# Cross attention with a second, turned score product instead of transposed probabilities

**Profiler page.** How to read it: one execution, slowest core, us unless ns; L and a number is a source line. 1 busy time by engine, 2 the same in 40 slices (tenths; PEclk the granted TensorE clock), 3 DMA queues, 4 the chain that set the end, 5 groups by cost and what they waited for, 6 DMA issues and landing times. The chain is left out here.

```text
span 1885.3 us, 39159 instructions
## 1 busy us (share of the span) xinstructions
PE 1683.7 (89%) x10116; PEld 1020.2 (54%) x10117; DVE 1343.9 (71%) x3881; ACT 1033.2 (55%) x2063; POOL 591.7 (31%) x702
## 2 busy tenths in 40 slices
PE   4875899999969979999999999958689999999998
PEld 2543455555546655555565566547545455555554
DVE  3665777777627769899899999834455488888884
ACT  1233576676735569899999999924332122222221
POOL 2011122222225411133123213045357255555541
PEclk9997799999989989999999999988789999999999
DMA  3999456555357672334433332257622233333334
GB/s 120 251 273 254 93 104 113 101 103 111 59 164 241 223 214 65 85 67 102 103 90 80 93 95 65 62 178 249 200 78 86 85 51 56 56 56 56 56 50 123
DMA packets 357199, 221.83 MB, mean 118 GB/s; under 512 B 219189, under 2 KB 332734, under 8 KB 357054
## 3 DMA queue, kind: packets, MB, share of 16 engines
q1 hardware_dynamic: 327302, 152.78, 32.1%
q0 software_dynamic: 28032, 66.61, 15.3%
q10 hardware_dynamic: 1792, 1.57, 0.3%
HBM read 142.82 MB, written 80.81 MB: 119 GB/s over the span
## 5 line engine op out<-in xcount | busy, mean ns | idle before, releaser
L747 DVE CUSTOM_DVE_ANT_0 xa_neg<-xa_sc,kx_bias 128x512 f32<-128x512 f32 x512 | 337.1, 687 | 54.2 <-PE xa_sc L702 46.4
L794 ACT ACTIVATE xa_prob<-xa_neg,xa_nmax 128x512 f32<-128x512 f32 x512 | 352.6, 723 | 23.1 <-DVE xa_nmax L747 19.7
L712 PE MATMUL xa_ptp<-k_ident,xa_prob 128*128 128x128 f32 x2048 | 314.3, 276 | 3.0 <-ACT xa_prob L794 1.9
L712 PEld LDWEIGHTS xa_ptp<-k_ident,xa_prob 128*128 128x128 f32 x2048 | 251.4, 142 | 65.8 <-issue 20.6
L1067 DVE CUSTOM_DVE_ANT_0 sa_neg<-sa_sc,kf_causal 128x128 f32<-128x128 f32 (+3 forms) x512 | 231.8, 488 | 73.9 <-PE sa_sc L989 66.0
L2012 PE MATMUL ff_hp<-xk_w,ff_xgT 128*128 x576 | 259.1, 592 | 0.0
L1102 ACT ACTIVATE sa_pT<-sa_ring 128x512 f32<-128x512 f32 (+3 forms) x512 | 201.2, 444 | 101.8 <-PE sa_ring L1028 93.1
L702 PE MATMUL xa_sc<-hx_ks,hx_qs 96*128 96x512 bf16 x512 | 198.8, 389 | 18.5 <-DMA hx_ks<-scratch_parts 11.0
L780 ACT COPY xa_pT<-xa_ptp 128x512 f32<-128x512 f32 x320 | 183.6, 574 | 0.0
L989 PE MATMUL sa_sc<-hs_ks,hs_qs 96*128 96x128 bf16 (+3 forms) x512 | 154.7, 314 | 9.4 <-PEq L80 7.5
L2012 PEld LDWEIGHTS ff_hp<-xk_w,ff_xgT 128*128 128x128 f32 x576 | 103.8, 190 | 103.3 <-issue 103.3
(11 more groups left out here) (242 smaller groups left out, 2921.3 us busy)
## 6 DMA issues: line engine op xcount, KB each, us to landing
scratch_qkv<-ps_qkv SPq DMA_DIRECT2D x32, 384.0 KB, 3.4
scratch_parts<-ps_parts POOLq DMA_DIRECT2D x28, 384.0 KB, 4.0
scratch_parts<-pc_parts POOLq DMA_DIRECT2D x28, 384.0 KB, 2.7
ps_src<-scratch_qkv SPq DMA_DIRECT2D x64, 128.0 KB, 4.3
kx_mask<-in_mask_Bx1xSxS_ik_dram SPq DMA_DIRECT2D x8, 1024.0 KB, 5.6
rt_raw<-in_L_ffn_w_dram SPq DMA_DIRECT2D x16, 512.0 KB, 5.6
hx_qs<-scratch_parts SPq DMA_DIRECT2D x32, 192.0 KB, 2.9
hx_qs<-scratch_parts SPq DMA_DIRECT2D x96, 64.0 KB, 2.7
```

The lines of the kernel that those rows point to most:

```text
L712: last = nc.tensor.transpose(ptp[:, i % NPT, kt * P:(kt + 1) * P], prob[:, i % NP_, kt * P:(kt + 1) * P], k["ident"][:])
L747: nc.vector.tensor_tensor_reduce(out=neg[:, j % NA], in0=sc[:, bank_of(j)], in1=bias[:, t], scale=-1.0, scalar=HUGE, op0=ALU.add, op1=ALU. ...
L794: nc.scalar.activation(prob[:, j % NP_], neg[:, j % NA], ACT.Exp, bias=nmax[:, j % NM:j % NM + 1], scale=-1.0).then_inc(prob_done, 1)
```

**Old kernel.**

- median of 3 executions: 1879.51 us (1877.71 to 1880.4)
- the profiled execution's own time: 1886.85 us
- its span in the trace: 1885.3 us
- granted TensorE clock, mean: 0.961
- PE busy over the span: 1683.7 us (89%)
- DVE busy: 1343.9 us (71%)
- ACT busy: 1033.2 us (55%)
- POOL busy: 591.7 us (31%)

**Computes.**

```python
Q, K, V = heads(query, Wq, bq), heads(key, Wk, bk), heads(value, Wv, bv)
scores = jnp.einsum('bhqd,bhkd->bhqk', Q, K) / jnp.sqrt(jnp.float32(D))     # D = 16
scores = scores + adj[None, None, :, :]
scores = jnp.where(mask == 0, jnp.float32(-jnp.inf), scores)
weights = jax.nn.softmax(scores, axis=-1)
out = jnp.einsum('bhqk,bhkd->bhqd', weights, V)
```

**Change tried.** The probabilities are no longer turned. As before PE makes the scores and DVE takes the negated row minimum, now only for the minimum's sake. POOL splits a quad's 4 x 512 minima into three bf16 parts, PE turns them into rows, DVE copies those to SBUF, and three DMAs put them as rows 96 to 98 beside the queries' stack, where the keys' stack holds ones. 32 units later a second product, with keys and queries exchanged, makes the scores already turned (keys on partitions, 512 queries along a row) minus the maximum, and adds them onto a PSUM bank that holds the turned bias. The exponential reads this bank and writes pT. The bank is filled ("seeded") for three key tiles of four by a copy from a turned bias kept in SBUF (on ACT; on DVE for the last units of all), and for the fourth, as for the first head of a batch, by four transposes on PE. PV comes one quad later, ACT's copy of acc moves to DVE, and the stacks of queries and keys have four slots instead of two.

```diff
-        NSC, NPT, NA, NP_, NM = 3, 4, 4, 8, UNITS
-        PV_AT = (8, 10, 13, 2)
-        KEEP_AT, TURN_AT, NORM_AT = 2, 4, 5
+        NSC, NST, DEPTH, NC = 3, 4, NS * HD, NPART
+        PV_AT, LAST = (1, 4, 7, 10), 3
+        MAX_AT, KEEP_AT, LEAD = 6, 11, 2
...
+        def by_engine(i):
+            iq, h, kt = unit(i)
+            return kt < TT - 1 and not (iq == 0 and h == 0)
+        def kept(i):
+            iq, h, kt = unit(i)
+            return kt < TT - 1 and iq == 0 and h == 0
+        def late(i):
+            return i >= UNITS - 2 * QU + LEAD
...
             # SyncE
+            def put_rows(sp, b, q):
+                slot = (q - 1) % NQUAD
+                sp.wait_ge(mrow_done, b * NQUAD + q)
+                for part in range(NC):
+                    sp.dma_start(qs[DEPTH + part:DEPTH + part + 1, slot].rearrange("o h s -> o (h s)"),
+                                 mrow[part * QUAD:(part + 1) * QUAD]).then_inc(m_in, 16)
...
             # GpSimd, split_max
+                    then(nc.gpsimd.tensor_copy(mp(0), wide(nmax[:, q])))
+                    then(nc.gpsimd.tensor_tensor(wide(mrest[:]), wide(nmax[:, q]), mp(0), ALU.subtract))
+                    then(nc.gpsimd.tensor_copy(mp(1), wide(mrest[:])))
+                    then(nc.gpsimd.tensor_tensor(wide(mrest2[:]), wide(mrest[:]), mp(1), ALU.subtract))
+                    then(nc.gpsimd.tensor_scalar(alive[:, q], nmax[:, q], -FILL / 2, None, ALU.is_lt))
+                    nc.gpsimd.tensor_copy(mp(2), wide(mrest2[:])).then_inc(mparts_done, 1)
...
             # TensorE
-                        for kt in range(S // P):
-                            last = nc.tensor.transpose(ptp[:, i % NPT, kt * P:(kt + 1) * P],
-                                                       prob[:, i % NP_, kt * P:(kt + 1) * P], k["ident"][:])
-                        last.then_inc(turned, 1)
+                    i = j - 2 * QU
+                    n = i + 1
+                    if exists(n, first) and not by_engine(n):
...
+                        for tq in range(TT):
+                            block_ = bias[:, tq, nt * P:(nt + 1) * P] if nq == 0 else bias2[:, tq]
+                            last = nc.tensor.matmul(bank(n)[:, tq * P:(tq + 1) * P], block_, k["ident"][:],
+                                                    start=tq == 0, stop=tq == TT - 1, is_transpose=True)
...
+                    if jj == MAX_AT and mq is not None:
...
+                        for t_ in range(TT):
+                            last = nc.tensor.matmul(max_rows[0:NC * QUAD, t_ * P:(t_ + 1) * P],
+                                                    mparts[:, t_].rearrange("p c h -> p (c h)"), k["identb"][:],
+                                                    start=True, stop=True)
...
+                        nc.tensor.matmul(bank(i), ks[:, iq, h, kt * P:(kt + 1) * P], qs[:, iq, h], start=False, stop=True,
+                                         skip_group_check=True).then_inc(st_done, 1)
...
             # VectorE, after the score's reduction
+                    if j >= UNITS and exists(n, first) and by_engine(n):
+                        dve.wait_ge(exp_done, b * UNITS + n - NST + 1)
+                        dve.wait_ge(bt_done, B * (TT - 1))
+                        nc.vector.tensor_copy(bank(n), biasT[:, unit(n)[2]]).then_inc(seeded_d, 1)
...
             # ScalarE
-                        nc.scalar.activation(prob[:, j % NP_], neg[:, j % NA], ACT.Exp,
-                                             bias=nmax[:, j % NM:j % NM + 1], scale=-1.0).then_inc(prob_done, 1)
+                    i = j - 2 * QU
+                    n = i + LEAD
+                    if j < UNITS and exists(n, first) and by_engine(n):
+                        act.wait_ge(exp_done, b * UNITS + n - NST + 1)
+                        act.wait_ge(bt_done, (b + n // UNITS) * (TT - 1) + unit(n)[2] + 1)
+                        nc.scalar.copy(bank(n), biasT[:, unit(n)[2]]).then_inc(seeded_a, 1)
...
+                    if exists(i, first):
+                        iq, h, kt = unit(i)
...
+                        act.wait_ge(st_done, b * UNITS + i + 1)
+                        nc.scalar.activation(pT[:, iq % 2, h, kt], bank(i), ACT.Exp).then_inc(exp_done, 1)
```

More of the change, by code:

```diff
@@ L579, in attention_cross @@
         s.sems += held["scope"].sems
[L580 to L609, removed]
+        (sc_done, neg_done, m_step, mparts_done, mp_done, mrow_done, m_in, bt_turned, bt_done, seeded_a, seeded_d,
+         st_done, exp_done, pv_done, oT_done, oturned, den_done, inv_done, rsum_done, o_done) = (s.sem(n) for n in (
+            "sc_done", "neg_done", "m_step", "mparts_done", "mp_done", "mrow_done", "m_in", "bt_turned", "bt_done",
+            "seeded_a", "seeded_d", "st_done", "exp_done", "pv_done", "oT_done", "oturned", "den_done", "inv_done",
+            "rsum_done", "o_done"))
@@ new lines, in place_of, with unit, bank @@
+        def place_of(jj):
+            return (jj + (jj >= MAX_AT)) % NSC
+        assert (QU + 2) % NSC == 0 and QU % NST == 0
+        max_rows, turned_o = sc[:, MAX_AT % NSC], sc[:, (QU + 1) % NSC]
+        def unit(i):
+            u = i % UNITS
+            return u // QU, u % QU // TT, u % TT
+        def bank(i):
+            return st[:, i % NST]
+        def by_engine(i):
[4 more added lines that the diff above has]
+            return kt < TT - 1 and iq == 0 and h == 0
@@ new lines, in attention_cross, with engine_seeds, late_seeds, exists @@
+        PER_BATCH = sum(by_engine(i) for i in range(UNITS))
+        def engine_seeds(b, i):
+            return (b + i // UNITS) * PER_BATCH + sum(by_engine(n) for n in range(i % UNITS + 1))
+        def late(i):
+            return i >= UNITS - 2 * QU + LEAD
+        def late_seeds(i):
+            return sum(by_engine(n) and late(n) for n in range(i + 1))
+        def exists(i, first):
+            return i < UNITS and not (first and i < 0)
+        def lagging(q, n, first):
+            return q - n if q - n < NQUAD and not (first and q < n) else None
@@ L614, in run @@
                 emit(eng, 0, range(UNITS), True)
-                with eng.Fori(1, B) as b:
+                emit(eng, 1, range(UNITS), False)
+                with eng.Fori(2, B) as b:
                     emit(eng, b, range(UNITS), False)
-                emit(eng, B - 1, range(UNITS, UNITS + 2 * QU), False)
+                emit(eng, B - 1, range(UNITS, UNITS + (LAST + 1) * QU), False)
             return run
@@ L652, in _, with next_v, ahead @@
             def _(sp):
-                loads(sp, 0, True)
-                load_shared_biases(sp)
-                with sp.Fori(1, B - 1) as b:
-                    loads(sp, b, False)
-                loads(sp, B - 1, False, last=True)
+                def next_v(b, q):
+                    sp.wait_ge(pv_done, b * NQUAD + q - 3)
+                    load_cross_v(sp, scratch, held, b if q >= 2 else b - 1, (q - 2) % NQUAD)
+                def ahead(b, q, first=False, last=False):
+                    if not (first and q == 0):
+                        put_rows(sp, b, q)
+                    if not first:
+                        next_v(b, q)
+                    if not (last and q >= 2):
+                        if not (first and q < 2):
+                            sp.wait_ge(st_done, b * UNITS + (q - 1) * QU)
+                        load_cross(sp, scratch, held, b if q < 2 else b + 1, (q + 2) % NQUAD)
+                    if q == 1:
+                        if not last:
+                            if not first:
+                                sp.wait_ge(fill_done, b * TT)
+                            sp.dma_start(mask[:], batch_mask(w, b + 1)).then_inc(mask_in, 16)
+                        load_biases(sp, b)
+                for q in range(NQUAD):
+                    ahead(0, q, first=True)
+                load_shared_biases(sp)
+                for q in range(NQUAD):
+                    ahead(1, q)
+                with sp.Fori(2, B - 1) as b:
+                    for q in range(NQUAD):
+                        ahead(b, q)
+                for q in range(NQUAD):
+                    ahead(B - 1, q, last=True)
+                put_rows(sp, B - 1, NQUAD)
+                for q in range(2):
+                    next_v(B, q)
                 sp.wait_ge(bias_in, (NE + 1) * 3 * 16)
@@ L661, in _, with store, split_max, then @@
             def _(pool):
+                def store(b, q):
+                    wait_apart(pool, k, o_done, b * NQUAD + q + 1)
+                    pool.dma_start(orows[bass.ds(b, 1), q].rearrange("o p t f -> (o p) t f"),
+                                   o[:, q % 2].rearrange("p (t h) e -> p t (h e)", t=TT)).then_inc(o_out[q % 2], 16)
+                def split_max(b, q):
+                    first = isinstance(b, int) and b == 0
+                    n = [0]
+                    def then(ins):
+                        n[0] += 1
+                        ins.then_inc(m_step, 1)
```

(162 more changed lines are left out.)

75 lines of the change are left out of this document (26 added, 49 removed).

**Estimate beforehand.** PE was taken as today's bound, ACT and PE about equally full afterwards at 0.95 us a unit; 22 + 456 + 17 + 8 + 5 made a 508 us stage against 536, so 1851 us, range 1828 to 1884.

**Outcome.** Run time went up by 0.66%.

| | before | after |
|---|---|---|
| median | 1879.95 us (1877.71 to 1884.86, 6 runs) | 1894.43 us (1887.98 to 1896.41, 6 runs) |
| ratio to before | | 1.0066, 95% interval 1.0045 to 1.0086 |
| the profiled execution's own time | 1886.85 us | 1894.3 us |
| its span | 1885.3 us | 1892.7 us |
| first score to last output's start, in the trace | 695.6 to 1231.5, 535.9 us | 696.6 to 1240.7, 544.1 us |

The change made the kernel 0.66% slower. The stage that it touches grew by 8.2 us; the two traces' spans differ by 7.4 us, so the trace places the loss in cross attention. The medians differ by more, 14.5 us.

A forecast was written before the change was run, and what follows sets the result against it.

The forecast's parts named there:

- A stage of 508 us: Cross attention, first score to last output: forecast 508 us against 536 before, 28 us off.
- the pace: Steady part of cross attention: 480 units at 0.95 us each, 456 us.
- the lead-in: Start of cross attention: 32 steps at DVE's pace, about 0.7 us each, 22 us, as the second product lags.
- the tail: End of cross attention: 32 last units seeded by DVE at 0.55 us, 17 us; last PV and normalisation, 8 us.
- waits at batch borders 5: Term of the cross attention sum: 5 us for waits at the borders between batches.
- The step that ACT and PE would be equally full: Cross attention after the change: ACT 0.91 to 0.94 us a unit, PE 0.88, or 0.95 with the same loss; 0.95 taken.
- 0.88 us of work a unit: PE in cross attention: two 217 ns products, 108 of transposes, 265 of PV and 70 make 0.88 us.
- The slow side: Cross attention: ACT's copies into PSUM and exponentials don't overlap, 1.07 us a unit; stage 560 us, kernel 1903; slower overall had 0.15.

**Why the prediction of a faster kernel was wrong.**

A stage of 508 us was forecast (1851 us in all, 28 off); it took 544.1, and the kernel 1894.43. The costs of single instructions came out as forecast. Two waits for which the sum had only 5 us took 22.7, and the terms for the pace, the lead-in and the tail were too small: lead-in 24.0, pace 467.4, tail 30.1 and waits 22.7 us as measured, against 22, 456, 25 and 5.

**The main cause.** Two new waits, 22.7 us of the stage together, turned a gain into a loss. Undoing both and nothing else gave 1864.05 us, 0.9905 of the kernel before (0.9874 to 0.9936; the kernel before had 1882.43 us beside it), with a stage of 521.4 us against 535.9 before and 544.1 with the change as it was made. So the new way of making pT is worth 14.5 us of the stage, as DVE, ACT and PE all do less; and the change as built gave them away. The step of the forecast that cost it the sign is "waits at batch borders 5", which stood in the sum without a reason.

**Wait one: code.** At five of the seven borders between batches, where DVE's loop goes back, DVE stood still for 2.3 to 2.7 us, and PE and ACT after it. An 8 KB packet of instructions started each time as DVE stopped: 23 packets of an instruction queue in four turns of the loop, where there were none before the change. With the loop written out for DVE the waits went, 14.8 us of the stage (1875.52 us in all, ratio 0.9969, interval 0.9945 to 0.9994). With the loop kept and 64 one-column memsets put ahead of it they went as well, 12.0 us of the stage (1878.40 us, ratio 0.9995, interval 0.9967 to 1.0023). So neither the loop nor its length costs by itself; with the same loop 64 instructions further on the stops were gone. The change rewrote the loop's body and moved it, and no run says which of the two brought the stops. Part of the price is TensorE's granted clock, which was 0.50 for 3.4 us behind three of the five stops: these quads took 18.9 to 19.8 us, those behind the other two stops 17.4 and 17.9, and the same quads without a stop 15.8. The trace named POOL's bias sums as releaser of these waits; that was only what had ended last nearby. In this kernel a fetch and a stop came with each of the five turns in the trace, 2.3 to 2.7 us each. By what rule the place of the code decides over them no run shows.

**Wait two: the mask.** In the new order of SyncE, the engine that issues the loads, the next batch's mask came after a wait for the second product. POOL then waited 43.6 us in all for it, copied the bias block late, and PE stood 1.1 to 2.0 us at the fourth quad of six batches, all others behind it. With the mask's load moved ahead of that wait the stage took 12.1 us less (1877.59 us, ratio 0.9985, interval 0.9970 to 1.0001). The forecast had counted what each engine does, and nothing of what stands ahead of a load in its queue.

**The pace of a unit was forecast as 0.95 us; without the two waits it is 0.974** (467.4 us for 480 units: 491.4 us of scores less a lead-in of 24.0). The step that ACT and PE would be equally full was half right. ACT's work was well sized: 7 instructions of 0.50 us for 4 units, 0.875 a unit, better than the 0.91 to 0.94 forecast. But cutting ACT's seed copies to 64 of 512 columns, which leaves out part of the bias, left the pace unchanged and moved the kernel only to 1885.62 us (ratio 1.0021). In the kernel without the two waits, the product with V was cut to a quarter of the queries for three of the four key tiles: this took the quad from 15.65 to 14.7 us and the kernel from 1864.05 to 1836.41 us. PE is the pace. The forecast gave it 0.88 us of work a unit, and it was busy for 0.94 (60.4 us for 64 units). It had counted transposes for one unit in four, 512 in all, but the first head of every batch needs them for all its key tiles: 608, some 0.02 us a unit. And a block of the product with V starts 0.31 us or more after the product ahead of it, where another product starts after 0.22; four such blocks a quad make another 0.02. On top come waits that were not counted one by one, 0.3 us for the maximum row in every quad and for the normalisation once per batch.

**The lag of 32 units was forecast at 22 us ahead and 25 behind; it took 24.0 and 30.1.** In the changed kernel the first second product starts at 720.6 us, 24.0 after the first score. Behind the last score came 22.9 us of second products, 0.72 us each instead of 0.55, and 7.2 us of product with V and normalisation. Which engine sets the 0.72 no run shows. Before, 12 us followed the last score. The lag costs some 42 us, of the 56 that the scores' steady part gives (467.4 us for 480 units instead of 523.8 for 512).

**The slow side was named for the wrong reason.** It was said that the kernel would be slower if ACT's copies and exponentials did not overlap (1.07 us a unit). They do, 0.50 us from one start to the next with records of 0.60. The 560 us given for that case don't add up either: 480 units at 1.07 with the other terms of the sum make 566.

**What to carry to other kernels.**

When a change makes the shares of the busiest engines fall and the time rise, list the gaps over a microsecond and see what they have in common. Here gaps at every turn of a loop, and none at the same place ahead of the loop, meant the loop's code; gaps at another place of every batch meant one late transfer. If instruction queues carry packets in the middle of a loop that had none before, move or unroll the loop before judging the change: the same algorithm measured 1.0066 and 0.9969 of the kernel before. And when an engine's queue gets a new wait, check all that is issued behind it, even what has nothing to do with the change.

**What the runs showed of the hardware beyond that.**

A small DVE instruction took 1.00 us instead of 0.17 while POOL worked on a bias sum. The timelines of the changed kernel at the border of batches 1 and 2:

```profile
814.04 4.97 POOL L751 TENSOR_TENSOR kx_bias<-kx_fill,kx_adj 128x512 f32<-128x512 f32 x4 [8.90 <-DVE xa_nmax L880]
...
816.33 0.17 DVE L908 TENSOR_TENSOR xa_den<-xa_alive,xa_sc 128x16 f32<-128x16 f32 x1
816.53 0.25 DVE L910 RECIPROCAL xa_inv<-xa_den 128x16 f32<-128x16 f32 x1
816.82 1.00 DVE L912 TENSOR_TENSOR xa_rsum<-xa_alive,xa_inv 128x16 f32<-128x16 f32 x1
```

The product of alive and inv, both in SBUF, has 16 columns and takes 0.17 us elsewhere (at 883.22 and 949.31 us). Here it ended at 817.82 us, just after POOL's third sum (814.04 + 3 x 1.24 = 817.76), while the product before it, with one operand in PSUM, took 0.17 us during POOL's second sum, and the reciprocal between them 0.25 us during the third. The product's time goes with the sums: behind the five stops of the changed kernel, where all four sums were over when it began, it took 0.17 to 0.23 us, and in the kernel without the two waits, each time during a bias sum of POOL, 0.82 to 0.91 us at all seven borders. Not all work of POOL's does this: during a mask fill (798.06 to 799.98 us) the product took 0.17 us at 799.58. By what means the two are tied was not shown, and whether this adds to the path was not tried.
